# A decoder layer on eight cores: B-C products left in PSUM, decay matrices by a select and biased exponentials

### What does this kernel compute?

```python
A_cs = jnp.cumsum(Ac, axis=-1)
L = jnp.exp(segsum(Ac))            # exp(A_cs[i] - A_cs[j]) for i >= j, else 0
M = jnp.einsum('bcihn,bcjhn->bcijh', Ch, Bh) * jnp.transpose(L, (0, 2, 3, 4, 1))
Y_diag = jnp.einsum('bcijh,bcjhp->bcihp', M, hc)
```

### Which lines change?

The B-C products have a PSUM bank of their own, cb, from which VectorE reads them in the product with the decay matrices; nothing masks them. GpSimd no longer subtracts: an affine select sets the entries of the rows that lie outside the causal triangle to 3.0e38. ScalarE computes exp(bias - row) with the partition's own cumulative sum as bias, in one instruction for each head and chunk (four for a tile); there is no clamp. The bank for cb is taken from the projections, which now go round three banks by halves instead of two for each half. The waits change with it.

```diff
-PROJ_BANKS = 2
+PROJ_BANKS = 3
...
-        first_ps = [bank("first_ps%d" % i) for i in range(PROJ_BANKS)]
-        second_ps = [bank("second_ps%d" % i) for i in range(PROJ_BANKS)]
+        half_ps = [bank("half_ps%d" % i) for i in range(PROJ_BANKS)]
+        cb = bank("cb_ps")
...
-        cb = sb("cb", [P, T])
...
-            return (second_ps if half else first_ps)[p % PROJ_BANKS][:, 0:T]
+            return half_ps[(2 * p + half) % PROJ_BANKS][:, 0:T]
...
-                own = acs_tok[:, :, 2 * i:2 * i + 2].rearrange("p c h -> p h c").unsqueeze(3).to_broadcast([P, 2, TT, P])
-                nc.gpsimd.tensor_tensor(rows, rows, own, ALU.subtract).then_inc(dif_done, 1)
+                rows = m_mat[:, i % M_RING].rearrange("p h (c t) -> p (h c) t", c=TT)
+                nc.gpsimd.affine_select(rows, rows, [[0, 2 * TT], [1, P]], ALU.is_ge, far, base=0,
+                                        channel_multiplier=-1).then_inc(rows_set, 1)
...
-                act.wait_ge(clamped, i + n)
-                at = m_mat[:, i % M_RING:i % M_RING + n].rearrange("p r h t -> p (r h t)")
-                nc.scalar.activation(at, at, ACT.Exp, scale=-1.0).then_inc(exp_done, n)
-
-            def clamp(i):
-
-
-                act.wait_ge(dif_done, i + 1)
-                at = m_mat[:, i % M_RING].rearrange("p h t -> p (h t)")
-                nc.scalar.activation(at, at, ACT.Relu).then_inc(clamped, 1)
+                act.wait_ge(rows_set, i + n)
+                for j in range(i, i + n):
+                    for h in range(2):
+                        for c in range(TT):
+                            at = m_mat[:, j % M_RING, h, c * P:(c + 1) * P]
+                            ins = nc.scalar.activation(at, at, ACT.Exp, bias=acs_tok[:, c, 2 * j + h:2 * j + h + 1],
+                                                       scale=-1.0)
+                    ins.then_inc(exp_done, 1)
...
-                nc.vector.tensor_tensor(pair, pair, cb[:].unsqueeze(1).to_broadcast([P, 2, T]), ALU.mult
+                nc.vector.tensor_tensor(pair, pair, cb[:, 0:T].unsqueeze(1).to_broadcast([P, 2, T]), ALU.mult
                                         ).then_inc(m_done, 1)
...
-                if g:
-                    dve.wait_ge(m_done, U * g)
-                nc.vector.tensor_tensor(cb[:].rearrange("p (c t) -> p c t", c=TT),
-                                        tr_ps[:, 0:T].rearrange("p (c t) -> p c t", c=TT),
-                                        causal[:].unsqueeze(1).to_broadcast([P, TT, P]), ALU.mult
-                                        ).then_inc(cb_done, 1)
...
-                nc.vector.tensor_copy(cb_off[:], tr_ps[:, T:T + P]).then_inc(cb_off_done, 1)
+                nc.vector.tensor_copy(cb_off[:], cb[:, T:T + P]).then_inc(cb_off_done, 1)
...
-                q = p - PROJ_BANKS
-                if q >= 0 and half and tile_at(q) is not None:
+                q, was = divmod(2 * p + half - PROJ_BANKS, 2)
+                if q >= 0 and was and tile_at(q) is not None:
                     pe.wait_ge(gate_done, tile_at(q) + 1)
                 elif q >= 0:
-                    pe.wait_ge(conv_done, conv_at(q) + half + 1)
+                    pe.wait_ge(conv_done, conv_at(q) + was + 1)
...
-                    pe.wait_ge(hc_done, U * g)
+                    pe.wait_ge(m_done, U * g)
...
-                    nc.tensor.matmul(tr_ps[:, cols], bT[:, cols], cT[:, cols], start=True, stop=True)
-                ins = nc.tensor.matmul(tr_ps[:, T:T + P], bT[:, 0:P], cT[:, P:2 * P], start=True, stop=True)
+                    nc.tensor.matmul(cb[:, cols], bT[:, cols], cT[:, cols], start=True, stop=True)
+                ins = nc.tensor.matmul(cb[:, T:T + P], bT[:, 0:P], cT[:, P:2 * P], start=True, stop=True)
...
-                if i % U == 0:
-
-                    pe.wait_ge(cb_off_done, i // U + 1)
```

More of the change, by code:

```diff
@@ L31 @@
 LAST = 8
+FAR = 3.0e38
 START = 15
@@ L141, in ssm_block @@
         ident = early.ident
-        causal = sb("causal", [P, P])
         ones = sb("ones", [P, P])
@@ L216, in ssm_block @@
         silu_done = sem("silu_done"); gate_done = sem("gate_done")
-        dif_done = sem("dif_done"); clamped = sem("clamped"); exp_done = sem("exp_done")
+        rows_set = sem("rows_set"); exp_done = sem("exp_done")
         m_done = sem("m_done"); off_mat_done = sem("off_mat_done")
-        cb_ready = sem("cb_ready"); cb_done = sem("cb_done"); cb_off_done = sem("cb_off_done")
+        cb_ready = sem("cb_ready"); cb_off_done = sem("cb_off_done")
         tr_ready = sem("tr_ready"); hc_done = sem("hc_done"); hcd_done = sem("hcd_done")
@@ L242, in _ @@
                 sp.dma_start(x_tok[:, t], A["x"][:, t]).then_inc(s_x[t], 16)
-            for dst, src in ((ident, "ident"), (causal, "causal"), (norm_w, "norm_w"), (dt_bias, "dt_bias"),
+            for dst, src in ((ident, "ident"), (norm_w, "norm_w"), (dt_bias, "dt_bias"),
                              (a_log, "a_log")):
@@ L342, in _, with set_rows @@
             nc.gpsimd.tensor_tensor(rs[:], ss[:], minus_half[:, 0:TT], ALU.pow).then_inc(pool_step, 1)
-            def row_dif(i):
+            far = nc.gpsimd.to_reg(FAR)
+            def set_rows(i):
                 pool.wait_ge(row_loaded[i % M_RING], 16 * (i // M_RING + 1))
-                if i == 0:
-                    pool.wait_ge(vec_step, V["acs_tok"])
-                rows = m_mat[:, i % M_RING].rearrange("p h (c t) -> p h c t", c=TT)
-                own = acs_tok[:, :, 2 * i:2 * i + 2].rearrange("p c h -> p h c").unsqueeze(3).to_broadcast([P, 2, TT, P])
-                nc.gpsimd.tensor_tensor(rows, rows, own, ALU.subtract).then_inc(dif_done, 1)
+                rows = m_mat[:, i % M_RING].rearrange("p h (c t) -> p (h c) t", c=TT)
+                nc.gpsimd.affine_select(rows, rows, [[0, 2 * TT], [1, P]], ALU.is_ge, far, base=0,
+                                        channel_multiplier=-1).then_inc(rows_set, 1)
             def off_matrix(i):
@@ L408, in _ @@
             for i in range(3):
-                row_dif(i)
+                set_rows(i)
             for k in range(NPAIRS + LAST):
@@ L433, in _ @@
                 if at is not None and at >= 3:
-                    row_dif(at)
+                    set_rows(at)
             pool.wait_ge(vec_step, V["var"])
@@ L446, in _ @@
                 nc.scalar.activation(sq_junk, x_tok[:, t, :], ACT.Square, accum_out=ss[:, t:t + 1]).then_inc(act_step, 1)
-            act.wait_ge(s_const, 5 * 16)
+            act.wait_ge(s_const, 4 * 16)
             nc.scalar.activation(a_exp[:], a_log[:], ACT.Exp).then_inc(act_step, 1)
@@ L465, in _ @@
             act.wait_ge(pe_step, E["dt"])
-            nc.scalar.activation(dt_abs, second_ps[1][:, 0:T], ACT.Abs, bias=dt_bias[:]).then_inc(act_step, 1)
+            nc.scalar.activation(dt_abs, cb[:, 0:T], ACT.Abs, bias=dt_bias[:]).then_inc(act_step, 1)
             act.wait_ge(act_step, TT + 2)
@@ L567, in _ @@
                     split_hi(k + 2)
[L568 to L573, removed]
+                if k == 2:
+                    act.wait_ge(vec_step, V["acs_tok"])
+                    exps(0, EXP_TILES)
                 i = tile_at(k - 6)
@@ L618, in _ @@
                      "xn" if t == TT - 1 else None, wait=t == TT - 1)
-            dve.wait_ge(s_const, 5 * 16)
+            dve.wait_ge(s_const, 4 * 16)
             for k in range(KD):
@@ L732, in _ @@
             dve.wait_ge(act_step, TT + 2)
-            step(nc.vector.tensor_scalar(dt_u, second_ps[1][:, 0:T], dt_bias[:], None, ALU.add), "u")
+            step(nc.vector.tensor_scalar(dt_u, cb[:, 0:T], dt_bias[:], None, ALU.add), "u")
             dve.wait_ge(act_step, TT + 3)
@@ L786, in _ @@
                 if i is not None:
-                    if i % U == 0:
-                        dve.wait_ge(cb_done, i // U + 1)
                     mix_heads(i)
@@ L826, in _ @@
             pe.wait_ge(vec_step, V["xn"])
-            pe.wait_ge(s_const, 5 * 16)
+            pe.wait_ge(s_const, 4 * 16)
             for k in range(KD):
@@ L836, in _ @@
                 pe.wait_ge(vec_step, V["hT%d" % k])
-                ins = nc.tensor.matmul(second_ps[1][:, 0:T], w_dt[:, k, :], hT[k], start=k == 0, stop=k == KD - 1)
+                ins = nc.tensor.matmul(cb[:, 0:T], w_dt[:, k, :], hT[k], start=k == 0, stop=k == KD - 1)
             ins.then_inc(pe_step, 1)
@@ L845, in project @@
                     wait_low(pe, p)
-                q = p - PROJ_BANKS
-                if q >= 0 and half and tile_at(q) is not None:
+                q, was = divmod(2 * p + half - PROJ_BANKS, 2)
+                if q >= 0 and was and tile_at(q) is not None:
                     pe.wait_ge(gate_done, tile_at(q) + 1)
                 elif q >= 0:
-                    pe.wait_ge(conv_done, conv_at(q) + half + 1)
-                if p == 1 and half:
-                    pe.wait_ge(vec_step, V["u"])
+                    pe.wait_ge(conv_done, conv_at(q) + was + 1)
                 ps = proj_ps(p, half)
```

(13 more changed lines are left out.)

### Where does the old version spend its time?

How to read it: one execution, slowest core, us unless ns; L and a number is a source line. 1 busy time by engine, 2 the same in 40 slices (tenths; PEclk the granted TensorE clock), 3 DMA queues, 4 the chain that set the end, 5 groups by cost and what they waited for, 6 DMA issues and landing times. The chain is left out here.

```text
span 585.0 us, 11095 instructions; the slowest of 8 cores (579.1 to 585.0 us)
## 1 busy us (share of the span) xinstructions
PE 512.5 (88%) x3761; PEld 399.8 (68%) x3761; DVE 492.9 (84%) x796; ACT 400.2 (68%) x693; POOL 405.8 (69%) x463
## 2 busy tenths in 40 slices
PE   3697989998999898899889989988997568899995
PEld 2686868987988787788779878877984432232541
DVE  2938999999999999999999999999997345784444
ACT  3469978878786987889698778969774023477331
POOL 3343799997989788898979889997989512321000
PEclk9889998999999999999999999999999786999979
DMA  7699946775875689499657836983332221252500
GB/s 197 230 227 316 275 155 231 165 244 130 226 201 176 194 171 247 122 204 224 207 161 191 228 109 213 218 286 98 82 91 54 73 67 56 61 173 75 216 2 9
DMA packets 42026, 96.61 MB, mean 165 GB/s; under 512 B 5936, under 2 KB 17680, under 8 KB 40721
## 3 DMA queue, kind: packets, MB, share of 16 engines
q1 hardware_dynamic: 41969, 95.89, 58.3%
HBM read 93.92 MB, written 1.90 MB: 164 GB/s over the span
## 5 line engine op out<-in xcount | busy, mean ns | idle before, releaser
L635 DVE TENSOR_TENSOR w_lo<-w_raw,w_hi 128x1024 fp32r<-128x1024 f32 x70 | 116.7, 1666 | 1.3 <-ACT w_hi L456 1.3
L647 DVE SCALAR_TENSOR_TENSOR conv_acc<-first_ps,conv_w,conv_acc 128x255 f32<-128x255 f32 (+2 forms) x216 | 103.2, 478 | 14.2 <-ACT conv_acc L481 9.0
L352 POOL TENSOR_TENSOR m_mat<-m_mat,acs_tok 128x512 f32<-128x512 f32 x64 | 97.5, 1525 | 15.2 <-DMA m_mat<-acs_rows 15.2
L858 PE MATMUL first_ps<-h_hi,w_hi 128*128 128x256 f32 x288 | 88.9, 309 | 5.3 <-DVE w_lo L635 3.1
L858 PE MATMUL second_ps<-h_hi,w_hi 128*128 128x256 f32 x288 | 88.2, 306 | 0.0
L858 PE MATMUL first_ps<-h_hi,w_lo 128*128 128x256 f32 x288 | 82.8, 287 | 0.0
L858 PE MATMUL second_ps<-h_lo,w_hi 128*128 128x256 f32 x288 | 82.5, 286 | 0.0
L858 PE MATMUL second_ps<-h_hi,w_lo 128*128 128x256 f32 x288 | 82.4, 286 | 0.0
L858 PE MATMUL first_ps<-h_lo,w_hi 128*128 128x256 f32 x288 | 82.4, 286 | 0.0
L691 DVE SCALAR_TENSOR_TENSOR wo_lo<-wo_raw,gnorm,wo_hi 128x512 fp32r<-128x512 f32 x64 | 79.0, 1234 | 1.0 <-ACT wo_hi L504 1.0
L456 ACT CAST w_hi<-w_raw 128x1024 fp32r<-128x1024 f32 x72 | 74.8, 1040 | 5.9 <-DMA w_raw<-in_w_main 5.9
(11 more groups left out here) (253 smaller groups left out, 1235.9 us busy)
## 6 DMA issues: line engine op xcount, KB each, us to landing
w_raw<-in_w_main SPq DMA_DIRECT2D x72, 512.0 KB, 5.1
m_mat<-acs_rows SPq DMA_DIRECT2D x64, 256.0 KB, 6.3
wo_raw<-in_w_out SPq DMA_DIRECT2D x32, 512.0 KB, 7.6
off_mat<-exp_acs SPq DMA_DIRECT2D x64, 128.0 KB, 5.9
w<-in_w SPq DMA_DIRECT2D x6, 1024.0 KB, 6.1
wo_raw<-in_ctxT SPq DMA_DIRECT2D x1, 1024.0 KB, 12.0
early_space<-in_wq SPq DMA_DIRECT2D x1, 1024.0 KB, 10.8
wo<-in_wo SPq DMA_DIRECT2D x1, 1024.0 KB, 4.9
```

What stands on the lines that cost most here:

```text
L352: nc.gpsimd.tensor_tensor(rows, rows, own, ALU.subtract).then_inc(dif_done, 1)
L635: nc.vector.tensor_tensor(w_lo[:, p % W_RING].rearrange("p j k o -> p (j k o)"), w_raw[:, p % RAW_RING].rearrange("p j k o -> p (j k o)"), ...
L647: ins = nc.vector.scalar_tensor_tensor(acc[:, k:], src[:, :T - k], conv_w[:, col, KC - 1 - k:KC - k], acc[:, k:], ALU.mult, ALU.add)
L858: ins = nc.tensor.matmul(ps, w[:, p % W_RING, half, k, :], h[:, k, :], start=k == 0 and i == 0, stop=k == KD - 1 and i == 2)
```

### How fast was the old version?

| what | value |
|---|---|
| median time | 601.36 us |
| the profiled execution: span of the slowest core | 585.0 us |
| spans of the eight cores | 579.1 to 585.0 us |
| busy PE, DVE, ACT, POOL | 512.5, 492.9, 400.2, 405.8 us |
| from 200 to 250 us: busy PE, DVE, ACT, POOL | 46.35, 49.36, 39.75, 44.29 us |
| from 460 to 585 us: busy PE, DVE, ACT, POOL | 102.73, 69.64, 50.31, 25.04 us |

### What was predicted before the run?

The prediction took VectorE to bound the state-space stage; a gross gain of 18 us less a 10 us charge for delay left 8 us off 601.4, or 593.4 us. It predicted 593.5 us, range 582 to 607.

### Did it help?

The edit cost 3.4% of the run time.

The changed kernel takes 624.06 us (median of 4 runs, 621.3 to 626.7) against 601.24 us of before (median of 4, 598.0 to 601.84): slower, with a ratio of 1.034, 95% interval 1.029 to 1.040.

A forecast was written before the change was run, and what follows sets the result against it.

The forecast's parts named there:

- What bounds the stage: State-space stage: VectorE is the bound, busy for 49.4 of 50 us, and TensorE's waits there end on VectorE's hc.
- The gross gain: VectorE time in the state-space stage: removed and shortened work was put at 18 us in all.
- the masked copies: VectorE's eight masked copies of the B-C products, 411 ns each, are removed: 3.3 us gained.
- the product: VectorE's 64 products of decay and cb, 852 ns each, shorten by 0.17 us with one PSUM input: about 11 us.
- less contention with GpSimd: GpSimd's pass over the rows reads one tensor instead of two, so VectorE's two-input operations shorten: an estimated 4 us.
- The ceiling of the gain: TensorE waits 22.6 us for VectorE's hc, so it can take about that gain and no more.
- The burst: ScalarE's exponentials: 16 instructions instead of one, 3.2 us or more instead of 1.9, delaying tap and w_hi split 1.3 to 2.5 us.
- The charge for delay: Late tap and w_hi split plus the wait for one of three half banks: 0.6 us for each of 16 bursts, 10 us.
- case for the other side: Burst and bank wait idle VectorE 1.7 us per burst, 27 us against gross 18; time near 610 us; slower had chance 0.30.

### Why was the prediction wrong?

**Main cause.** ScalarE's burst of exponentials over four tiles went from 1.92 to 4.81 us, and the short ring of three half banks let its delay through to TensorE. With each burst made one wide exponential, without the bias, in the otherwise changed kernel, the whole took 583.8 us instead of 624.1. The state-space block then ended at 438.1 instead of 475.5 us, on cores at full granted clock. With the long bursts kept and a fourth half bank added, at the output projection's expense (its two halves are mixed), the block ended at 460.1 us, about where it ended before the change, at 460.7. Neither part does it alone. The ring of three with the old bursts made the whole span 5.3 us longer, and the select and long bursts with the four old banks ended the block 3.0 us later. Both together, with the product still read from SBUF, ended it 24.5 us later.

**What bounds the stage: right.** The prediction took VectorE, busy for 49.4 of 50 us, as the bound of the kernel before. A gain in it does carry through: with the B-C products in PSUM and the old short bursts the block ended 9.1 us earlier, in spite of the ring.

**The gross gain: right in kind, too small.** The forecast was 18 us: 3.3 for the masked copies, 11 for the product, 4 for less contention with GpSimd. The product went from 852 to 678 ns, 64 x 0.174 = 11.1 us, as forecast. The last term was mis-sized. VectorE's weight split fell from 1666 to 1388 ns (70 times, 19.5 us) and the output-weight split from 1234 to 1046 (64 times, 12.0 us), 31 us where 4 were put. In all VectorE was busy for 39.7 us less. GpSimd's lighter pass is only part of that: on core 0 the two splits took 1678 and 1227 ns before, 1628 and 1094 with the select and the biased exponentials alone, 1593 and 1239 with the ring of three alone, and 1506 and 1122 with the ring and the product from PSUM but GpSimd's old subtraction. How the 31 us divide is not shown. The Trainium skill ("SBUF — State Buffer", the section on the two separate sides) says that a VectorE operation with two inputs in SBUF and a GpSimd operation that reads SBUF lock each other out, for a whole instruction. By that rule the product from PSUM should no longer vary, and the trace agrees: 680 to 1293 ns before, 673 to 681 ns after.

**The ceiling of the gain: not contradicted.** The prediction let TensorE take about 22.6 us, its waits for VectorE. The variant with short bursts, the fastest tried, ended the block 22.6 us earlier. That the figures are the same to a tenth may well be chance: one kernel at this value does not show a ceiling, and the waits counted were those of one core from 60 to 420 us.

**The burst: this step failed.** The prediction said "a burst is 3.2 us or more instead of 1.9", from a 128-wide activation of 295 ns that had no bias operand. With the bias it took 389 ns, 300 ns apiece in a row, so 16 take 4.81 us. The trace of before had an activation of that size with a bias, 402 ns, and it should have carried the sum:

```profile
L551 ACT ACTIVATE early_space<-early_space,neg_last 128x128 f32<-128x128 f32 x1 | 0.4, 402 | 3.4 <-DVE neg_last L751 3.4
```

The Trainium skill ("ScalarE: Activation LUTs", What ACT_TABLE_LOAD costs) gives about 280 ns + 0.833 ns per element for a bias given by a per-partition pointer, 186 ns + 0.833 for an immediate one, and about 93 ns of overlap in a row. For 128 elements that is an estimate of 387 and 293 ns, and the rows agree.

**The charge for delay: this step failed most.** The prediction charged "0.6 us for each of 16 bursts, 10 us in all" for the late tap and the short ring together. The length of the bursts alone cost 2.3 us each, 37.4 us, in the changed kernel. Less the 22.6 us that it gains with short bursts, this leaves the 14.8 us by which the block ended later. The delay was averaged against slack, but with three half banks little of it is absorbed: of 2.9 us added to a burst, 2.3 reach the end. The prediction's own case for the other side had this very mechanism, 1.7 us of VectorE's idle time a burst and about 610 us, at a chance of 0.30; it too was short of what was measured. It should have been the likeliest case, since the prediction's own figures had the tap late by 1.3 to 2.5 us and TensorE tied to the convolution behind it.

**What was not forecast: the granted clock.** At like clock the change costs 14.8 us in the block. The medians differ by 22.9. In the profiled execution after, all eight cores had a granted clock of 0.72 to 0.80 over the attention and expert blocks, where core 0 took 135.4 us; in that before they had 0.80 to 0.99, and core 0 took 122.1 us. Six of the eight had 0.81 from 100 to 200 us too. The same low clock is seen on some cores in other executions of the kernel before (means of about 0.88), whose spans were some 597 us where those of cores at 0.95 or more were some 583. That the low clock makes up the difference of the medians is argued from this and not shown. Why every run after had it is open; no run here tells it.

### What carries over to other kernels?

An operation taken off the bounding engine is worth only what the other engines' bursts leave of it: before splitting one wide instruction of a non-bounding engine into many, set the new length of the burst against the distance by which its consumers run ahead. Price the new instructions by a row with the same operands, here a bias by pointer and not an immediate one. A buffer taken from a ring to make room is not free even where no engine waits for it now, and together with a longer burst it can cost more than the two apart (here 24.5 us for both, 5.3 and 3.0 for each).

### What did the runs show of the hardware?

TensorE's granted clock has a third value here, 0.81 for long stretches, between the levels of 1.2 and 2.4 GHz. It comes by pairs of cores: in the run with select and bias alone, cores 2 and 3 had 0.73 to 0.80 in the attention stage and took 133.1 and 134.8 us for it, while cores 0 and 1 of the same die had 0.80 to 0.94 and took 124.1 and 123.3 us. The Trainium skill ("TensorE: Matmul & The Clock Gate", the note on a peak-current limiter in Seeing it yourself) tells of a limiter that sets a die to 13/16 of the clock when three of its cores run dense matmuls. The value agrees (13/16 is 0.8125). That it takes a whole die does not, nor that dense work on all cores brings it: in the profiled execution before, all eight cores had 1.00 from 150 to 400 us, with TensorE of core 2 busy for 46 to 47 of every 50 us.

GpSimd's affine select of 128x512 in float32 took 640 ns at the median (625 to 1629, mean 905), where the subtraction that it replaced took 1497 (1038 to 2037, mean 1525).
